# Cross-attention on one core: K operands in one tile, ones rows in 64 pieces, GpSimd's root chain first, unread products in the first steps

## The diff under test

All `KS` buffers become one tile, so that one DMA per row writes the ones of all four buffers, from a source of 64 partitions (1 KB each). On GpSimd the root chain of group t+3 moves ahead of the residuals (`rest`), and the addition of the output bias to X (`XB`) moves from the end of the step to the place right after the last parts, one group later than before; the reload of X now waits for it. ScalarE takes the last exponential of a step before it normalises X. TensorE gets unread products before the conditioning products, in steps -2 to 2, and before each maxima product of step 0.

```diff
-        head_ones = sb("head_ones", [64, GB, 2, L], bf16)
+        head_ones = sb("head_ones", [2 * 64, GB // 2, 2, L], bf16)
...
-        KS = [sb(f"KS{i}", [P, HP, GB, 2 * L], bf16) for i in range(RING)]
+        KS = sb("KS", [P, RING, HP, GB, 2 * L], bf16)
...
-            for i in range(RING):
-                sp.dma_start(KS[i][SROWS:AROWS, :, :, :],
-                             head_ones[2 * HP:6 * HP, :, :, :]).then_inc(kones_in, 16)
+            for r in range(4):
+                sp.dma_start(KS[SROWS + r:SROWS + r + 1, :, :, :, :],
+                             head_ones[64 * (r // 2):64 * (r // 2) + 64, :, :, :]).then_inc(kones_in, 16)
...
                     sp.wait_ge(bstat_ready[0], t + 4)
+                    sp.wait_ge(xb_ready, t + 1)
...
+                if norm and maxima:
+                    root_links(t + 3)
                 rest(1)
                 rest(0)
-                if norm and maxima:
-                    root_links(t + 3)
                 last_part(1)
                 last_part(0)
                 if t == -2:
                     root_links(2)
+                if 0 <= t + 1 < GROUPS:
+                    if t == -1:
+                        pool.wait_ge(bp_in, 16)
+                    if since(t, 3):
+                        pool.wait_ge(y_ready, t - 2)
+                    nc.gpsimd.tensor_tensor(XB[:, (ring + 1) % RING], X[:, (ring + 1) % RING],
+                                            bp_all[:, :].unsqueeze(1).to_broadcast([P, NP, H]),
+                                            ALU.add).then_inc(xb_ready, 1)
...
-                if prep:
-
-                    if late:
-                        pool.wait_ge(y_ready, t - 1)
-                    if t == -2:
-                        pool.wait_ge(bp_in, 16)
-                    nc.gpsimd.tensor_tensor(XB[:, (ring + 2) % RING], X[:, (ring + 2) % RING],
-                                            bp_all[:, :].unsqueeze(1).to_broadcast([P, NP, H]),
-                                            ALU.add).then_inc(xb_ready, 1)
...
+                exp_of_slot(7)
+                if norm and maxima:
                     normalised_x()
-                exp_of_slot(7)
...
             pe.wait_ge(ident_ready, 2)
+            occupied(-4, 6)
             pe.wait_ge(silu_ready, 1)
...
             ins.then_inc(ada_done, 1)
+            occupied(-4, 4)
...
                 def scores_q(j):
 
+                    if t == 0:
+                        occupied(t, 2)
...
                                 occupied(t, 8)
+                            elif t == 1:
+                                occupied(t, 4)
...
                 if prep:
+                    if t <= 2:
+                        occupied(t, 3)
                     pe.wait_ge(xn_ready, t + 3)
...
                 if prep and not maxima:
+                    occupied(t, 4)
                     pe.wait_ge(cn_ready, t + 4)
...
                 if prep:
+                    if not maxima:
+                        occupied(t, 3)
                     pe.wait_ge(q_ready, t + 3)
...
                 if norm and (t == -3 or maxima):
+                    if t < 2:
+                        occupied(t, 4)
                     pe.wait_ge(cn_ready, t + 4)
```

More of the change, by code:

```diff
@@ L298, in k_stack @@
                             if K_TERMS[term] == part:
-                                sp.dma_start(KS[(ring + 2) % RING][term:SROWS:TERMS, :, :, :],
+                                sp.dma_start(KS[term:SROWS:TERMS, (ring + 2) % RING, :, :, :],
                                              kspread[:, part, :, :, :]).then_inc(k_in[part], 16)
@@ L329, in _ @@
             sp.wait_ge(y_out, 16 * GROUPS)
-            sp.wait_ge(kones_in, 16 * RING)
+            sp.wait_ge(kones_in, 16 * 4)
         @block.gpsimd
@@ L575, in _ @@
             for h2 in range(2):
-                nc.vector.memset(head_ones[32 * h2:32 * h2 + 32, :, h2, :], 1.0)
-                ins = nc.vector.memset(head_ones[32 * h2:32 * h2 + 32, :, 1 - h2, :], 0.0)
+                nc.vector.memset(head_ones[64 * h2:64 * h2 + 64, :, h2, :], 1.0)
+                ins = nc.vector.memset(head_ones[64 * h2:64 * h2 + 64, :, 1 - h2, :], 0.0)
             ins.then_inc(ones_ready, 1)
@@ L778, in scores_k @@
                 for b in range(GB):
-                    ins = nc.tensor.matmul(T_ps[j % 2][:, b * L:(b + 1) * L], KS[ring][0:AROWS, j, b, :],
+                    ins = nc.tensor.matmul(T_ps[j % 2][:, b * L:(b + 1) * L], KS[0:AROWS, ring, j, b, :],
                                            QS[ring][0:AROWS, j, b * L:(b + 1) * L], start=True, stop=True)
@@ L808, in scores_q @@
                                 S_ps[j % 2][64 * b:64 * b + 64, n * 2 * L:(n + 1) * 2 * L],
-                                QS[ring][0:SROWS, j, c:c + L], KS[ring][0:SROWS, j, 2 * n + b, :],
+                                QS[ring][0:SROWS, j, c:c + L], KS[0:SROWS, ring, j, 2 * n + b, :],
                                 start=True, stop=True)
@@ L822, in scores_of_slot @@
                             if not late:
-                                pe.wait_ge(kones_in, 16 * RING)
+                                pe.wait_ge(kones_in, 16 * 4)
                         scores_k(g, (ring - behind) % RING, j, since(t, behind + 1))
```

## The program it belongs to

```python
def _ada_ln(x, c, W_ss, b_ss):
    mu = mean(x); var = mean((x - mu) ** 2)
    h = (x - mu) / sqrt(var + EPS)
    scale, bias = split(silu(c) @ W_ss + b_ss, 2)
    return (1.0 + scale)[:, None, :] * h + bias[:, None, :]
xq  = _ada_ln(x_q, t_vec, Wss_q, bss_q)
xkv = _ada_ln(x_kv, t_vec, Wss_kv, bss_kv)
q   = (xq @ Wq + bq)           # 16 heads of 8
k,v = split(xkv @ Wkv + bkv)
attn = softmax(q @ k.T / sqrt(8))
return x_q + (attn @ v) @ Wp + bp
```

## Baseline

| | |
|---|---|
| time, median | 320.46 us |
| profiled execution: its own time, span | 312.84 us, 311.1 us |
| TensorE products, weight loads | 268.5 us (86%), 209.8 us (67%) |
| VectorE, ScalarE, GpSimd | 239.9 us (77%), 196.4 us (63%), 166.1 us (53%) |
| chain that ended last | PE 34%, DVE 18%, POOL 17%, issue 13%, ACT 8%, DMA 7% |
| DMA | 52.54 MB, mean 169 GB/s |

### Its profile

How to read it: one execution, slowest core, us unless ns; L and a number is a source line. 1 busy time by engine, 2 the same in 40 slices (tenths; PEclk the granted TensorE clock), 3 DMA queues, 4 the chain that set the end, 5 groups by cost and what they waited for, 6 DMA issues and landing times.

```text
span 311.1 us, 11690 instructions
## 1 busy us (share of the span) xinstructions
PE 268.5 (86%) x4681; PEld 209.8 (67%) x4681; DVE 239.9 (77%) x637; ACT 196.4 (63%) x418; POOL 166.1 (53%) x217
## 2 busy tenths in 40 slices
PE   2751765779999999999998999999999998999993
PEld 2420543565968686969686878787878787778782
DVE  7974678655898989898989898989898786646121
ACT  2663653482968686877787777778786865334440
POOL 7847574551747484848474757565656563020111
PEclk9996675795999999999999999999999999999998
DMA  6759999993688888897989797989785959110111
GB/s 176 192 69 227 229 230 216 187 220 80 164 220 198 209 200 195 208 214 188 217 202 208 195 204 191 209 215 203 209 197 137 206 147 205 36 40 4 41 36 34
DMA packets 57286, 52.54 MB, mean 169 GB/s; under 512 B 7056, under 2 KB 44816, under 8 KB 57232
## 3 DMA queue, kind: packets, MB, share of 16 engines
q1 hardware_dynamic: 57232, 51.79, 71.7%
HBM read 9.05 MB, written 4.19 MB: 43 GB/s over the span
## 4 chain that ended last, share of the span: by engine, by line
PE 34%; DVE 18%; POOL 17%; issue 13%; ACT 8%; DMA 7%; SPq 1%; POOLq 1%; DVEq 0%; ACTq 0%
PE O L792 9%; POOL rstd L354 6%; DVE bstat L561 5%; PE T L779 5%; PE bankC L870 5%; PE S L807 4%; PE bankA L880 4%; POOL parts L392 4%; POOL qk_res L384 4%; ACT XN L442 3%; DMA QS<-parts 3%; ACT parts L462 3%; DVE kspread L653 2%; DVE cT L632 2%; DVE xT L632 2%
## 5 line engine op out<-in xcount | busy, mean ns | idle before, releaser
L454 ACT ACTIVATE E<-T 128x512 f32<-128x512 f32 x128 | 75.8, 593 | 41.4 <-PE T L779 32.5
L660 DVE TENSOR_REDUCE nmax<-S 128x8 f32<-128x512 f32 x128 | 86.2, 685 | 19.1 <-PE S L807 18.0
L792 PEld LDWEIGHTS O<-VB,E 128*64 128x64 f32 x2048 | 71.6, 139 | 15.2 <-issue 12.0
L792 PE MATMUL O<-VB,E 128*64 128x18 f32 x2048 | 81.8, 213 | 0.2
L384 POOL TENSOR_TENSOR qk_res<-qk,parts 128x512 f32<-128x512 f32 x32 | 37.0, 1156 | 51.5 <-ACT parts L462 51.5
L779 PE MATMUL T<-QS,KS 100*128 100x64 bf16 x1024 | 51.5, 194 | 5.2 <-ACT E L454 3.5
L807 PE MATMUL S<-KS,QS 96*64 96x128 bf16 x1024 | 52.5, 230 | 2.6 <-DVE nmax L660 2.6
L653 DVE COPY kspread<-parts 64x512 bf16<-64x512 bf16 x96 | 44.3, 461 | 13.1 <-PE T L779 4.0
L807 PEld LDWEIGHTS S<-KS,QS 96*64 96x64 bf16 x1024 | 35.1, 112 | 23.3 <-issue 16.1
L779 PEld LDWEIGHTS T<-QS,KS 100*128 100x128 bf16 x1024 | 39.1, 98 | 12.3 <-ACT E L454 4.8
L462 ACT ACTIVATE parts<-qk 128x512 bf16<-128x512 f32 x32 | 20.0, 626 | 37.4 <-DVE qk L641 37.4
(11 more groups left out here) (74 smaller groups left out, 333.9 us busy)
## 6 DMA issues: line engine op xcount, KB each, us to landing
KS<-kspread SPq DMA_DIRECT2D x96, 256.0 KB, 5.1
QS<-parts SPq DMA_DIRECT2D x96, 128.0 KB, 4.9
C<-in_ctx_dram SPq DMA_DIRECT2D x16, 256.0 KB, 3.8
X<-in_x_dram SPq DMA_DIRECT2D x16, 256.0 KB, 4.3
out_dram<-Y SPq DMA_DIRECT2D x16, 256.0 KB, 3.1
QS<-nmaxT SPq DMA_DIRECT2D x16, 32.0 KB
KS<-head_ones SPq DMA_DIRECT2D x4, 64.0 KB
wss<-in_L_xcond_Wss_q_dram SPq DMA_DIRECT2D x1, 128.0 KB, 3.1
```

The lines of the kernel that those rows point to most:

```text
L454: nc.scalar.activation(E[:, j % 2, :], T_ps[j % 2][:, :], ACT.Exp, scale=SCALE).then_inc(exp_done[j], 1)
L660: nc.vector.tensor_reduce(nmax[:, :, j, :].rearrange("p h n -> p n h"), S_ps[j % 2][:, :].rearrange("p (n h k) -> p n h k", n=NP, h=2), AX ...
L792: ins = nc.tensor.matmul(O_ps[half][64 * b:64 * b + 64, at:at + VC], E[:, j % 2, (2 * n + b) * L:(2 * n + b + 1) * L], VB[ring][:, 2 * n + ...
```

## Forecast, written ahead of the run

It took the steady steps to be bound by a GpSimd-VectorE chain with TensorE nearly full, the first 75 us by low clock and full DMA engines. 320.5 - 5 (steady) - 4 (head) = 311.5 us, between 304.5 and 318 us.

## Measured

New time over old: 1.0143, so slower.

The changed kernel took 315.65 us (median of 11 runs, 313.93 to 319.80) against 315.81 us for the kernel before on the same chip (10 runs, 310.10 to 323.01). Among the undisturbed executions, which alone are compared since those of before spread so widely, the ratio is 1.0143 (95% interval 1.0093 to 1.0193): slower by 1.4%. The profiled executions point the same way: 315.74 us with a span of 313.9 us, against 312.84 and 311.1.

What follows compares the result with a forecast made beforehand.

Steps and rivals of the forecast that it cites:

- The last parts start about 2 us earlier: Steady steps, GpSimd: root chain ahead of the residuals removes 2.24 us before the last parts; counted as 5 us overall.
- The bias addition behind the last parts may hold up the third spread: Steady steps: bias addition to X, shaped like the 1.15 us residual, can hold up VectorE's spread, so not all returns.
- The products lift the clock in the first steps: First 75 us: added products lift the clock on three or four links, 1 us each at most; 4 us with ones.
- ones in 64 pieces: First steps, DMA: should shorten the early queue by 1 to 2 us; within the 4 us counted for the head.
- The gain would last: Whole kernel: no separate term; the sum keeps the first steps' 4 us to the end, with the tail not touched.
- The way to no gain, with 321 us: Head and steady steps: unread products precede ready operands, bias addition blocks the spread; gains are given back, ending at 321 us.
- The start of the sum, 320.5 us: Whole kernel: time of the kernel before, from which 5 and 4 us were subtracted to reach 311.5 us.

## Afterwards

### Why the prediction was wrong

It forecast 311.5 us against 320.5, a gain of 2.8%; the kernel became 1.4% slower. The main cause is GpSimd's new order. GpSimd makes for Q and K a residual each and from it the last of three parts; VectorE lays out ("spreads") each part of K with two copies. With the root chain (1/sqrt(var + eps) for a later group) moved ahead of the residuals, GpSimd's two last parts cover the second spread of K, whose copies then take 1.83 us instead of 0.58. The divided values, which VectorE makes next, come late, TensorE waits 0.67 us for them in every step, and the steady step grows from 15.77 to 16.20 us. Eight steps from about 118.7 us on took 129.60 us against 126.43, a loss of 3.2 us. With the second spread written as a reduction, everything else kept, the step fell to 15.74 us; with the last parts made to wait for the spread it fell to 15.78, and the kernel took 310.13 us. With ScalarE's order put back, or without the unread products, the step stayed at 16.20.

- *"The last parts start about 2 us earlier", counted as 5 us of gain.* This is the step that failed. The last parts do start 2.3 us earlier (8.77 us after the split of the maxima, at 176.00 us, where before it was 11.05, at 145.59), but the gap that was closed was in use: VectorE's second spread passed through it. The prediction took the root chain's 2.24 us on the chain of waits as removable time without asking what another engine does meanwhile. Nor did the runs show much to win. With the second spread written as a reduction the last parts start as early (8.79 us after the split) and yet the step took 15.74 us, against 15.77 before; TensorE still waited 0.21 us for the divided values, as the reductions take 1.36 us, and mostly 0.31 us for `xT`, the transposed X at the end of the chain that the change was to shorten. For `xT` TensorE had waited 2.8 us in eight steps before, and 2.0 us in that run: of the 5 us counted, less than 1 us in eight steps came back at that place.
- *The bias addition behind the last parts may hold up the third spread.* The mechanism was right (a copy of VectorE waits out a large operation of GpSimd), the victim was wrong. The third spread went from 1.54 to 0.58 us; the second was hit, by the last parts. Where the root chain was moved and the bias addition was left at the end of the step, the kernel took 342.69 us, so its new place most likely helped. That is argued, since that run lacks the other parts of the change as well.
- *The products lift the clock in the first steps, counted with the ones as 4 us.* Right in kind, too large in size. By the third full step the gain was 2.3 us (its maxima were split at 84.96 against 87.25 us), and the products alone gave that too, with a total ratio of 0.9952. Without them the rest of the change came to that place only at 91.77 us. Nor do they secure the clock everywhere: with ScalarE's order put back they were all there, yet the clock was at 0.50 from 60 to 70 us and that place came at 88.12 us. The share counted for ones in 64 pieces did not show: the early stacking transfer of Q took 7.89 us with them and 7.68 us with the products alone and the ones written as before.
- *The gain would last.* It did not. Between 85 and 118.6 us the changed kernel lost 2.1 us: 0.9 us by two steps of 16.20 us, the rest in a stretch at about 100 us where the clock is down (0.91 granted from 95 to 115 us). It comes in the same step as a TensorE wait of 0.67 us that ends at 97.75 us. Waits of 0.67 and 0.68 us that end at 81.56 and 115.22 us were not followed by such a fall, so what brought it on stays open.
- *The way to no gain, with 321 us,* named products that delay operands and a bias addition that blocks the third spread. The changed kernel is 2.4 us late at the first full step, and 2.1 us with the products alone (51.94 against 49.87 us), but both win that back within two steps; variants of the changed kernel with the same products come there between 49.64 and 51.90 us, so the delay is not firm. The third spread was not blocked (0.58 us).
- *The start of the sum, 320.5 us.* The two runs behind it lie near the top of that kernel's ten, 310.10 to 323.01 us, while the execution whose rows gave all the terms took 312.84 us. That the measured 315.65 us still lies between the stated 304.5 and 318 us is luck: the sum began too high, and the change lost time instead of winning 9 us.

The Trainium skill, page "SBUF — State Buffer", section "Who interferes with whom", says that a VectorE copy in a two-port mode and a GpSimd operation exclude each other for a whole instruction, while a reduction on trn2 never does. For the large operations the trace agrees: one of the second spread's copies lasted 1.16 us instead of 0.28 beside GpSimd's 128x512 operations, while the reductions in their place took 0.67 to 0.68 us each. For the root chain it differs, and the measurement decides: both copies passed in 0.58 us inside the 1.64 us of its operation on 128x8. No run shows whether the copies run in a two-port mode.

### What to carry to other kernels

Before moving work out of one engine's stretch on the chain of waits, list what the *other* engines do in that stretch: a slow operation on few columns may be the gap in which they run. VectorE's copies such as these (64x512 bf16 within SBUF) and GpSimd's operations on 128x512 should be laid out as one shared resource, with the unavoidable collision put where VectorE's next results are needed last: on the third spread it took 1.82 us and the step was 15.78 us, on the second 1.83 and 16.20. And where one part of a change helps at the start and another costs a little in each step, time them apart: the products alone, at 310.86 us, were better than the whole change.

### What the runs showed that was not expected

- A wait of about a microsecond can go with the loss of TensorE's clock for most of a step. In the run with the root chain moved alone this came four times: a wait of 0.98 or 0.99 us and one of 0.28 or 0.39, and right after them the lower of the two clock levels, in three of the four for 10 to 13 us (eight products of V in 2.06 us instead of 1.14); two of those steps took 21.3 us. In the steps of that run between them no wait was over 0.45 us and the clock did not fall anew. Such steps made a reorder of four small operations cost 9.9%. In the changed kernel, waits of 0.67 us had no such effect in the later steps (1.00 granted from 115 to 255 us). That the waits bring the fall about is argued from this order of events.
- Unread products at the start were worth more than their delay suggests: without them the changed kernel ran for 25 us (70 to 95 us) at a mean granted clock of 0.54 although TensorE was busy throughout. The fall came after waits of 0.63 and 0.89 us.
- The operation on 8 columns (1.64 us on GpSimd) let VectorE's copies pass at full rate, while the operations on 512 columns, at 1.16 us, did not. How long GpSimd is busy does not tell whether it is in the way.
